# Odd expert tiles of a mixture-of-experts layer add into a second array in device memory

### What does this kernel compute?

```python
x = x.reshape(B, C, H // PH, PH, Wd // PW, PW)          # 16 images, 36 patches of 768 values each: 576 tokens
...
h = h + attention(_layernorm(h))                         # 16 heads of 16, 256 columns
...
logits = -dist2 + jnp.einsum('bld,ed->ble', x, rw) + rb  # 16 experts
topv, topi = jax.lax.top_k(logits, TOP_K)                # TOP_K = 4
w = jax.nn.softmax(topv, axis=-1)
hidden = jax.nn.gelu(jnp.einsum('bld,efd->blef', x, w1) + b1, approximate=False)   # F = 1024
exp_out = jnp.einsum('blef,edf->bled', hidden, w2) + b2                            # D = 256
sel = jnp.take_along_axis(exp_out, topi[..., None], axis=2)
fused = jnp.sum(w[..., None] * sel, axis=2)
h = h + fused
```

### What does the change do?

Adds of tiles with odd number go to a second array, `odd_sum`, in device memory; those of even tiles stay with `out`. GpSimd waits, ahead of an add, for the add two tiles back (the last one into the same array), not for the one just issued. The semaphore `added` becomes two, one for each parity, and the waits of VectorE and SyncE count on them accordingly. `odd_sum` is set to zero by six DMAs ahead of the weight loads. After all the tiles, GpSimd waits for both semaphores and issues one accumulating DMA that adds 576 rows of `odd_sum` to `out`, and waits for it.

```diff
--- before.py
+++ after.py
@@ -135,6 +135,8 @@
             return ctx.enter_context(nc.semaphore(name))
 
         x_sorted = nc.dram_tensor("x_sorted", (E * E_TILES * P, ROW_W), fp32, kind="Internal").ap()
+
+        odd_sum = nc.dram_tensor("odd_sum", (TOK + P, D), fp32, kind="Internal").ap()
 
         const = sb("const", [P, CONST_COLS])
         row = sb("row", [P, ROW_COLS])
@@ -275,11 +277,13 @@
             sem(n) for n in ("lg_read", "pos_ps", "pos_read", "cnt_ps", "wf_ready", "wt_ps", "wt_ready", "b2_ps", "b2_out"))
         rows_ready, tables_ready, cum_ready = sem("rows_ready"), sem("tables_ready"), sem("cum_ready")
         blank_out, scattered, out_set, out_blank = (sem(n) for n in ("blank_out", "scattered", "out_set", "out_blank"))
+        odd_blank, all_added, merged = sem("odd_blank"), sem("all_added"), sem("merged")
+        added = [sem(f"added{j}") for j in range(2)]
         w1_in = [sem(f"w1_in{k}") for k in range(RING)]
         w2_in = [sem(f"w2_in{k}") for k in range(RING)]
         xg_in = [sem(f"xg_in{k}") for k in range(RING)]
-        xgT_ps, xgT_ready, up_ps, act_ready, y_ps, y_ready, added = (
-            sem(n) for n in ("xgT_ps", "xgT_ready", "up_ps", "act_ready", "y_ps", "y_ready", "added"))
+        xgT_ps, xgT_ready, up_ps, act_ready, y_ps, y_ready = (
+            sem(n) for n in ("xgT_ps", "xgT_ready", "up_ps", "act_ready", "y_ps", "y_ready"))
 
         block = ctx.enter_context(nc.Block())
 
@@ -343,6 +347,9 @@
             sp.dma_start(x_sorted.rearrange("(t p) n -> p t n", p=P),
                          blank[:, None, :].broadcast_to([P, E * E_TILES, ROW_W])).then_inc(blank_out, 16)
             sp.dma_start(out[TOK:TOK + P, :], blank[:, 0:D]).then_inc(out_blank, 16)
+            for t in range(ROW_TILES):
+                sp.dma_start(odd_sum[t * P:(t + 1) * P, :], blank[:, 0:D]).then_inc(odd_blank, 16)
+            sp.dma_start(odd_sum[ROW_TILES * P:TOK + P, :], blank[0:TOK + P - ROW_TILES * P, 0:D]).then_inc(odd_blank, 16)
 
             for i in range(RING):
                 if i == RING - 2:
@@ -372,7 +379,7 @@
                     sp.wait_ge(y_ps, i - (RING - 1))
                     sp.dma_start(w2_runs(k), w2exp[bass.ds(e, 1), :, :, :].rearrange("o u p n -> p (o u) n")
                                  ).then_inc(w2_in[k], 16)
-                    sp.wait_ge(added, 16 * (i - (RING - 1)))
+                    sp.wait_ge(added[k % 2], 16 * (r * (RING // 2) + k // 2 - RING // 2 + 1))
                     sp.dma_start(xg[:, k, 0:ROW_W], x_sorted[bass.ds(at * P, P), :]).then_inc(xg_in[k], 16)
                     if k + 1 < RING:
                         tiles_from(r, k + 1)
@@ -464,16 +471,20 @@
             pool.wait_ge(tables_ready, 1)
             used = pool.value_load(used_i[0:1, 0:1], min_val=SURE_TILES, max_val=TILES)
 
-            def add_rows(i, k):
+            def add_rows(k, before):
+
+                if before is not None:
+                    pool.wait_ge(added[k % 2], 16 * before)
                 pool.indirect_dma_start(
-                    out=out[:, :], out_offset=bass.IndirectOffsetOnAxis(ap=xg[:, k, AT_TOK:ROW_W].bitcast(u32), axis=0),
-                    in_=ysb[:, k % 2, :], in_offset=None, compute_op=ALU.add).then_inc(added, 16)
-                pool.wait_ge(added, 16 * (i + 1))
+                    out=(odd_sum if k % 2 else out)[:, :],
+                    out_offset=bass.IndirectOffsetOnAxis(ap=xg[:, k, AT_TOK:ROW_W].bitcast(u32), axis=0),
+                    in_=ysb[:, k % 2, :], in_offset=None, compute_op=ALU.add).then_inc(added[k % 2], 16)
 
             pool.wait_ge(out_blank, 16)
+            pool.wait_ge(odd_blank, 16 * (ROW_TILES + 1))
             for i in range(RING):
                 pool.wait_ge(y_ready, i + 1)
-                add_rows(i, i)
+                add_rows(i, i // 2 if i >= 2 else None)
             with pool.Fori(1, (TILES + SLACK) // RING) as r:
                 for pair in range(0, RING, 2):
                     with pool.If(r * RING + pair < used):
@@ -481,8 +492,18 @@
 
                             with pool.If(r * RING + k < used):
                                 pool.wait_ge(y_ready, r * RING + k + 1)
+                                pool.wait_ge(added[k % 2], 16 * (r * (RING // 2) + k // 2))
                             with pool.If(r * RING + k < used):
-                                add_rows(r * RING + k, k)
+                                add_rows(k, None)
+
+            odd = pool.snap(used // 2)
+            even = pool.snap((used + 1) // 2)
+            pool.wait_ge(added[0], even * 16)
+            pool.wait_ge(added[1], odd * 16)
+            pool.sem_inc(all_added, 1)
+            pool.wait_ge(all_added, 1)
+            pool.dma_start(out[0:TOK, :], odd_sum[0:TOK, :], accum_op=ALU.add, max_dma_last_dim=4608).then_inc(merged, 16)
+            pool.wait_ge(merged, 16)
 
         @block.scalar
         def _(act):
@@ -923,7 +944,7 @@
                 take_xT(i + 1, (i + 1) % RING)
                 dve.wait_ge(xg_in[i], 16)
                 if i >= 2:
-                    dve.wait_ge(added, 16 * (i - 1))
+                    dve.wait_ge(added[i % 2], 16 * (i // 2))
                 take_y(i, i, slice(i, i + 1))
 
             def tiles_from(r, k):
@@ -933,7 +954,7 @@
                     with dve.If(i + 1 < used):
                         take_xT(i + 1, (k + 1) % RING)
                     dve.wait_ge(xg_in[k], 16 * (r + 1))
-                    dve.wait_ge(added, 16 * (i - 1))
+                    dve.wait_ge(added[k % 2], 16 * (r * (RING // 2) + k // 2))
                     take_y(i, k, bass.ds(i, 1))
                     if k + 1 < RING:
                         tiles_from(r, k + 1)
```

### What does the profiler show before the change?

How to read it: one execution, slowest core, us unless ns; L and a number is a source line. 1 busy time by engine, 2 the same in 40 slices (tenths; PEclk the granted TensorE clock), 3 DMA queues, 4 the chain that set the end, 5 groups by cost and what they waited for, 6 DMA issues and landing times.

```text
span 329.0 us, 6185 instructions
## 1 busy us (share of the span) xinstructions
PE 288.2 (88%) x2075; PEld 257.6 (78%) x2075; DVE 115.3 (35%) x353; ACT 96.8 (29%) x295; POOL 103.1 (31%) x115
## 2 busy tenths in 40 slices
PE   6997898799685399999999999999999999999930
PEld 6876676578674377999999999999999998889920
DVE  5687699556556582111121112111111111112110
ACT  1421232254531310223333222233322223233300
POOL 4269835241305773013121111111121111112230
PEclk9799599799878556999999999999999999999995
DMA  7999999992771233487999989879999999891211
GB/s 244 336 320 296 317 277 266 397 387 80 238 276 56 92 110 95 122 267 229 341 274 345 338 264 320 279 231 286 288 286 295 292 297 274 287 297 19 32 16 16
DMA packets 48563, 78.01 MB, mean 237 GB/s; under 512 B 2896, under 2 KB 21280, under 8 KB 48544
## 3 DMA queue, kind: packets, MB, share of 16 engines
q1 hardware_dynamic: 43760, 71.49, 67.6%
q0 software_dynamic: 4496, 5.72, 9.4%
q10 hardware_dynamic: 288, 0.54, 0.5%
HBM read 60.45 MB, written 17.29 MB: 236 GB/s over the span
## 4 chain that ended last, share of the span: by engine, by line
DMA 34%; PE 33%; POOL 9%; DVE 9%; issue 9%; POOLq 1%; ACT 1%; SPq 1%; DVEq 0%; ACTq 0%
DMA out<-space 30%; PE ps L1212 10%; PE ps L1225 9%; POOL x_sorted L306 5%; PE ps L999 3%; DMA space<-in_x_tok 3%; PE ps L1058 2%; PE ps L1078 2%; PE ps L1045 2%; DVE kspace L722 2%; DVE stats L661 1%; POOL rstd L404 1%; PE ps L1100 1%; PE ps L1009 1%; DVE shiftW L686 1%
## 5 line engine op out<-in xcount | busy, mean ns | idle before, releaser
L468 POOL DMA_INDIRECT out<-space x25 | 38.9, 1555 | 154.6 <-DVE space L919 114.0
L623 ACT ACTIVATE space<-ps,wslots 128x128 f32<-128x128 f32 x136 | 38.9, 369 | 94.8 <-PE ps L1212 94.8
L1212 PEld LDWEIGHTS ps<-space,wslots 128*128 128x128 f32 x544 | 63.2, 192 | 3.1 <-DVE space L910 1.6
L1212 PE MATMUL ps<-space,wslots 128*128 128x128 f32 x544 | 63.8, 275 | 1.4 <-DVE space L910 1.4
L1225 PE MATMUL ps<-wslots,space 128*128 128x256 f32 x272 | 61.5, 379 | 0.0
L1225 PEld LDWEIGHTS ps<-wslots,space 128*128 128x128 f32 x272 | 50.4, 190 | 6.1
L913 DVE SCALAR_TENSOR_TENSOR eqw<-space,mine 128x4 f32<-128x4 f32 x25 | 5.5, 219 | 72.7 <-DMA out<-space 72.7
L1212 PEld LDWEIGHTS ps<-space,kspace 128*128 128x128 f32 x256 | 29.8, 192 | 1.2 <-DVE space L910 0.8
L1212 PE MATMUL ps<-space,kspace 128*128 128x128 f32 x256 | 30.0, 275 | 0.4 <-DVE space L910 0.4
L623 ACT ACTIVATE space<-ps,kspace 128x128 f32<-128x128 f32 x64 | 18.3, 369 | 40.3 <-PE ps L1212 40.3
L1225 PE MATMUL ps<-kspace,space 128*128 128x256 f32 x128 | 29.0, 379 | 0.0
(11 more groups left out here) (143 smaller groups left out, 316.6 us busy)
## 6 DMA issues: line engine op xcount, KB each, us to landing
wslots<-in_w1exp SPq DMA_DIRECT2D x17, 1028.0 KB, 6.9
wslots<-in_w2exp SPq DMA_DIRECT2D x17, 1024.0 KB, 9.0
x_sorted<-blank SPq DMA_DIRECT2D x1, 10600.0 KB, 47.6
kspace<-in_w1exp SPq DMA_DIRECT2D x8, 1028.0 KB, 6.4
kspace<-in_w2exp SPq DMA_DIRECT2D x8, 1024.0 KB, 8.6
space<-x_sorted SPq DMA_DIRECT2D x25, 132.5 KB, 3.2
space<-in_x_tok SPq DMA_DIRECT2D x4, 384.0 KB, 7.1
W_sb<-in_W SPq DMA_DIRECT2D x1, 768.0 KB, 7.0
```

What stands on the lines that cost most here:

```text
L468: pool.indirect_dma_start(out=out[:, :], out_offset=bass.IndirectOffsetOnAxis(ap=xg[:, k, AT_TOK:ROW_W].bitcast(u32), axis=0), in_=ysb[:, ...
L623: o = A.activation(hid[:, k % 2, fc, :], ps[:, 2 * (k % 2) + half, f * P:(f + 1) * P], ACT.Gelu, bias=wslot(k)[:, b1_at(fc):b1_at(fc) + 1])
L1212: o = mm(ps[:, 2 * (k % 2) + half, f * P:(f + 1) * P], wslot(k)[:, w1_at(c, fc):w1_at(c, fc) + P], xgT[:, k % 2, c, :], start=(c == 0), st ...
```

### How long did it take before?

| quantity | value |
|---|---|
| median of three runs | 329.18 us |
| time of the profiled execution | 330.85 us |
| span of its profile | 329.0 us |
| TensorE matmul busy | 288.2 us (88%) |
| GpSimd busy | 103.1 us (31%) |
| chain of waits, whole span | DMA `out<-space` 30%, PE L1212 10%, PE L1225 9% |
| the adds (L468) | 25, 1555 ns each on GpSimd, 3.7 / 6.3 / 9.2 us to landing (least / median / most) |
| VectorE idle ahead of L913, ended by an add landing | 72.7 us |
| matmul busy, 150 to 200, 200 to 250, 250 to 300 us | 50.00, 50.00, 48.83 us |

### What was expected?

TensorE was taken to bound the expert stage. The last add gains 4.5 us, but the merge (6.3 us plus 0.5 us of waits) lands 2.3 us later than the last add did: 331.5 us, 329.2 to 334.0 in 8 of 10 cases.

### Faster or slower?

The kernel now needs 1.2% more time.

The changed kernel takes 332.16 us (median of eight runs, 331.0 to 334.42), the kernel before 328.61 us on the same chip (326.89 to 330.56): a ratio of 1.0125, 95% interval 1.0088 to 1.0161. By this ratio it is 4.1 us slower (2.9 to 5.3); the two medians are 3.55 us apart.

What follows compares the result with a forecast made beforehand.

Steps and rivals of the forecast that it cites:

- The merge, put at 6.3 us plus 0.5 us ahead of it: At the kernel's end, unhidden: 4.7 to 7.9 us, taken as 6.3, after 0.5 us for GpSimd's last waits; landing near 325.4.
- A merge near 3.5 us, its strongest case for the other side: At the end: large packets accumulate much faster than 1 KB rows; kernel 328.6 us; chance of faster by over 0.2%: 0.15.
- The last add at 314.8 us instead of 319.29: In the tail: the last add goes about 0.9 us after its rows are ready and lands near 318.6, 4.5 us gained.
- TensorE's time lost to waits for adds, up to 1.9 us: In the expert stage: without stalls the last down projection ends at 313.2, not 315.06; most of 1.9 us is regained.
- The wait between the last two adds, put down to the landing of the first of them: In the tail: last tile scaled by 315.5, add starts at 319.29, because the add issued at 313.86 lands 3.83 us later.
- The span ending 5.9 us after the last landing, as before: At the kernel's end: the span ends about 5.9 us after the last add lands near 323.1.
- 4.5 us gained by the earlier last add: In the tail: with most of TensorE's 1.9 us regained, the last add lands near 318.6 instead of 323.1.

### Why was the prediction right, and which of its terms were off?

The forecast was 331.5 us (329.2 to 334.0), 2.3 us more than before, because a merge that nothing hides (the final DMA, which adds the second array to the output) costs more than an earlier last add gives back. That is the main cause of the measured loss, and it is shown: the final DMA takes 0.77 us to be issued after the last add has landed and 5.6 us to land itself, with every engine idle. Leaving it out of the changed kernel shortens the end of the span, counted from the start of the last add, from 14.4 to 8.1 us; putting it into the old kernel lengthens that end from 9.8 to 16.1 us. Both are 6.3 us. The times agree: without the merge the changed kernel took 322.41 us, a ratio of 0.9879 to the kernel before in place of 1.0125; and the old kernel went from 326.84 us with the zeroing alone to 333.18 us with zeroing and merge, which is 6.34 us by the medians, known to about 2 us.

The loss itself was put too low: measured were 4.1 us (2.9 to 5.3). Term by term:

- **The merge, put at 6.3 us plus 0.5 us ahead of it: right in kind, 0.4 us too dear.** It was bounded between 4.7 and 7.9 us from the DMA time of one add; measured were 5.6 and 0.77 us, 6.4 us together. Its 591 KB took 3.4 us of DMA time, between the 2.0 and 5.2 us assumed. With a quarter of the rows it took 3.3 us, so about 2.5 us are fixed, where the prediction had 2.7. A merge near 3.5 us, its strongest case for the other side, did not come. The Trainium skill (DMA: Bandwidth & Descriptors, Anatomy of one DMA) gives 2.0 us and the bytes at 436 GB/s; an estimate by that page would be 3.35 us for this merge. The trace agrees roughly on the fixed part and not on the rate: this copy within device memory that also adds moved its bytes at about 176 GB/s (591 KB in 3.4 us).
- **The last add at 314.8 us instead of 319.29: right for the pair of traces.** It started at 316.34 in an execution whose expert stage began 1.62 us later, so at 314.72 counted from the same start.
- **TensorE's time lost to waits for adds, up to 1.9 us: right for the one execution looked at, too large as a rule.** From the first up projection to TensorE's end it took 183.12 us before and 181.15 after. But two other executions with the old way of adding took 181.67 and 181.52 us, so they lost 0.5 and 0.4 us. The trace of before was an unlucky one in this.
- **The wait between the last two adds, put down to the landing of the first of them: true of 2.2 us, not of the other 1.6.** The last add was ready at 315.5 us and started at 319.29. The add before it had landed at about 317.7 us; the other 1.6 us were GpSimd's own branches and setup. In the two other executions with the old way of adding the last add started 3.4 us after TensorE's end, not 4.2, and with the change 1.6 us: a gain of 1.8 us.
- **The span ending 5.9 us after the last landing, as before: wrong.** It ended 4.25 us after the merge's landing. Before, GpSimd waited for each add right behind its issue, and walked the rest of its loop only after the last landing; in the changed kernel it walks it while the last add is under way. These 1.65 us were a gain that the sum left out.

That the terms come to 2.3 us all the same is in part luck, for their errors go against each other. The sum had 4.5 us gained by the earlier last add, TensorE's lost time included; a typical execution gains 0.5 us of lost time and 1.8 us by the earlier last add, so 2.3 us. Against these 2.2 us too many stand the 1.65 us of loop walking that the sum left out, and the merge, which was put a little too dear. A typical execution thus gains 4 us in all, against 6.3 us of merge, and that leaves 2.3 us.

The runs with all of the change say 2.9 to 5.3 us, and, with the zeroing put late, 2.1 to 5.1 us. So a part of the loss, from 0.6 us upwards by the first interval and possibly nothing by the second, isn't accounted for. The zeroing is not shown to be it: alone it measured 1.0006 (0.9968 to 1.0045). The start of the expert stage moved between 129.4 and 133.6 us over the traces, and two executions of the same code up to there were 2.94 us apart, by the clock that TensorE was granted between 86 and 97 us: 1.2 GHz in the one, 2.4 GHz in the other. The mean clock granted over a launch, as a part of full speed, points the same way: it was 0.911 over the eight launches of the changed kernel (334.42 us at 0.896, the longest, and 331.0 us at 0.917, the shortest), and 0.926 and 0.921 over the launches of the kernel before in the two later sets. About 0.005 of this is the idle end, where the clock stands at 0.50 for 12.2 us in the trace of the changed kernel and for 8.8 us before. The rest would be, by an estimate from these means, 3 to 7 us more at the half clock elsewhere. But the launches that the 1.0125 compares with have no clock on record, and what these microseconds would cost was not measured, so the cause of this part stays open.

What the prediction did not see at all is where the gain came from. The idea behind the change is that two adds in flight take the adds off the path. With one array, no merge, and nothing changed but that GpSimd waits for an add right ahead of the next one, not right behind its issue, the kernel took 325.49 us against 328.55 before, a ratio of 0.9904 (0.9867 to 0.9941), and TensorE lost no time to adds, 181.15 us, as with two arrays. In the old order the 1.3 to 1.6 us of branches and setup between a landing and the next issue stood in the chain of adds: with a median landing of 6.3 us that made, by estimate, about 7.6 us for an add, more than the 7.25 us of a tile on TensorE. Moved, they run while the add is under way. The median landing fell too, to 5.0 us, and how much of the gain in the middle of the stage is this and not the hidden branches was not separated. The Trainium skill (DMA: Bandwidth & Descriptors, Rules for kernel authors) has a rule for overlapping a DMA with compute, to wait late on its semaphore; this case's runs agree for the issuing engine's own instructions, with 3.1 us. As far as these runs show, the second array bought what the moved wait gives without one, and paid 6.3 us for it.

### What carries over to other kernels?

Before two targets are given to a chain of dependent DMAs, see what stands between a landing and the next issue: if the issuing engine waits right behind its own issue, move that wait to just ahead of the next issue, which here hid the engine's own instructions and the loop's exit and took 3.1 us off. A final pass that combines two partial results is paid in full, fixed time and bytes (6.3 us here), when nothing is left to run beside it; set it against the gain at the end, not against the waits removed in the middle. And take a term for time lost to waits from more than one execution where the clock or the DMA queues vary: the one profiled here showed 2.0 us where others showed 0.5.

### What was unexpected of the hardware?

- An accumulating copy within device memory took less DMA time for its bytes than the indirect adds: 591 KB in 3.4 us, against 131 KB in 1.16 us; 4.5 times the bytes in 2.9 times the time.
- The adds landed sooner once GpSimd no longer waited behind each issue: a median of 5.0 us in the changed kernel and also with one array and the wait moved, against 6.3 us before. Over all the traces it is 4.1 to 5.5 us in the new order and 6.3 to 6.4 us in the old. The least is 3.7 us in the kernel before, in the changed kernel and with one array and the wait moved. What shortens the median was not tried.
- The first up projection began at 129.42 us in one execution (the changed kernel without the merge), the earliest of all, but then took 6.75 us in place of 3.81: the clock was at half, 1.2 GHz, from 130 to 135 us, after TensorE had stood idle from 127 to 128 us and worked half of the time from 128 to 130. The early start was paid back with 2.94 us there.
